# Edge network of a graph kernel by pairs of tiles: the row is transposed once, then multiplied out

### Which function is being tuned?

```python
def mlp2(x, w1, b1, w2, b2):
    return jax.nn.relu(x @ w1 + b1) @ w2 + b2

x_dst = tfn_features[edge_dst]                 # gathered rows, [E, 64]
wk = mlp2(edge_features, k_w1, k_b1, k_w2, k_b2)
wv = mlp2(edge_features, v_w1, v_b1, v_w2, v_b2)
# tensor_product(x_e, sh, w, C): sum over s of sh[:, s] * (x_e @ C[:, s, :]), times w; 9 values of s
k = tensor_product(x_dst, edge_sh, wk, Cqk).reshape(-1, 8, 16)
v = tensor_product(x_dst, edge_sh, wv, Cv).reshape(-1, 8, 16)
attn = jnp.einsum('ehd,ehd->eh', q[edge_src], k)
```

### What does the change do?

The tiles are handled two at a time. ScalarE writes each gathered row of x twice side by side (`x_twice`); TensorE transposes the doubled rows, two transposes for a pair; VectorE multiplies the transposed rows, read from PSUM, by rows of sh that a DMA has spread over the partitions (`sh_load`), and so writes the outer product in transposed form, 128x1280 for a pair. `xs_out`, `low_part`, `w_out` and `products` take a pair in one instruction. In turn n VectorE multiplies out pair n+2, splits pair n+1 and takes the products of pair n-1, while TensorE transposes pair n+2 and multiplies pair n, and ScalarE doubles pair n+3. The gathers of x wait for `x_twice`; the gathers of q, their order among those of x, and their wait for `q_times_k` are as before.

```diff
-        p8_sh = c.take(NT * S10)
-        p8_xg = [c.take(D) for _ in range(G)]
+        p8_sh = [c.take(XC * U * P) for _ in range(2)]
+        p8_x = c.take(G * D)
+        p8_xg = [p8_x[:, j * D:(j + 1) * D] for j in range(G)]
+        p8_xd = [c.take(4 * D) for _ in range(2)]
         p8_q = c.take(G * OK)
         p8_qg = [p8_q[:, j * OK:(j + 1) * OK] for j in range(G)]
-        p8_xs = [c.take(XC * P) for _ in range(4)]
+        p8_xs = [t[:, :, :].rearrange("p w d -> p (w d)")[:, 0:XC * 2 * P] for t in (agg, t1)]
...
+            def sh_load(h, block):
+
+                def both(table):
+                    for r in range(2):
+                        sp.dma_start(p8_sh[h][r * D:(r + 1) * D, :],
+                                     table[ds(block, 1), r, :, :].rearrange("o c e -> (o c e)").partition_broadcast(D)
+                                     ).then_inc(S(f"ld_sh{h}"), 16)
+                with sp.If(shuffled):
+                    both(o_a9)
+                with sp.Else():
+                    both(A["edge_attr_9_rows"])
...
+            def feed(it, first, last):
                 for h in range(2):
-                    sp.wait_ge(S("hid_mm"), it * 2 + h)
+                    if not (last and h == 1):
+                        sp.wait_ge(S("hid_mm"), it * 2 + (h + 1))
+                        hold(sp)
+                        att_load(1 - h, it * 2 + (h + 1))
+                    sp.wait_ge(S("xs_made"), it * 4 + 2 * h)
                     hold(sp)
-                    att_load(h, it * 2 + h)
-                    v_store(h, ds(it * G + (h * U - G), U), it * G + (h * U - G + U + 2))
-            for h in range(2):
-                v_store(h, slice(NT - G + h * U, NT - G + (h + 1) * U), NT - G + (h + 1) * U + 2)
+                    sh_load(h, it * 2 + h)
+                    if not (first and h == 0):
+                        v_store(1 - h, ds(it * G + (h * U - 3 * U), U), it * 4 + (2 * h - 2))
...
-                    pool.wait_ge(S("xs_made"), i + U)
+                    pool.wait_ge(S("x_twice"), (i - G + U) // 2)
                 for t in range(i, i + U):
                     pool.indirect_dma_start(out=p8_xg[t % G], out_offset=None, in_=d_x,
...
+            def xs_out(p, n):
+                act.wait_ge(S("xs_made"), n + 3)
+                act.wait_ge(S("tp_mm"), n + 1)
+                nc.scalar.activation(xh[p % 2][:, :], p8_xs[p % 2], ACT.Copy).then_inc(S("xt_out"), 1)
+
+            def x_twice(p, n, turn, first=False):
+                for t in range(2):
+                    act.wait_ge(S(f"g_x{2 * p + t}"), turn * 16 + (GX_BASE + 16))
+                if not first:
+                    act.wait_ge(S("xs_tr"), n - 1)
+                pair = p8_x[:, p * 2 * D:(p + 1) * 2 * D].rearrange("p (t d) -> p t d", d=D)
+                nc.scalar.activation(p8_xd[p % 2].rearrange("p (t r d) -> p t r d", t=2, r=2),
+                                     pair.unsqueeze(2).to_broadcast([P, 2, 2, D]), ACT.Copy).then_inc(S("x_twice"), 1)
+
+            def w_out(p, n):
+                act.wait_ge(S("w_mm"), n + 1)
+                act.wait_ge(S("kv_made"), n + 1)
+                nc.scalar.activation(p8_wk[p % 2], ps[:, 2 + p % 2, :], ACT.Copy).then_inc(S("w_out"), 1)
...
-                for j in range(G):
-                    if not (last and j == G - 1):
-                        xs_out(j + 1, it * G + (j + 1))
-                    if j == 0:
-                        att_high(1, it * 2 + 1, it)
-                    if j == 2:
-                        act.wait_ge(S("w_mm"), it * G + 1)
-                        hid_out(1, it * 2 + 1)
-                    if j == 4 and not last:
-                        att_high(0, it * 2 + 2, it + 1)
-                    if j == 6 and not last:
-                        act.wait_ge(S("w_mm"), it * G + U)
-                        hid_out(0, it * 2 + 2)
-                    w_out(j, it * G + j)
-
+                for p in range(G // 2):
+                    n = it * 4 + p
+                    if last and p == 3:
+                        continue
+                    xs_out(p + 1, n + 1)
+                    if not last:
+                        h = p // 2
+                        if p % 2 == 0:
+                            att_high(h, it * 2 + (h + 2), it + 1)
+                        else:
+                            hid_out(h, it * 2 + (h + 2))
+                    w_out(p + 1, n + 1)
+                    if p == 0:
+                        x_twice(3, n + 3, it)
+                    elif not last:
+                        x_twice(p - 1, n + 3, it + 1)
...
-            def outer(j, i, it):
-
-                dve.wait_ge(S(f"g_x{j}"), it * 16 + (16 * (WS // RM) + 16))
-                dve.wait_ge(S("xs_tr"), i + 1)
-                V.tensor_tensor(p8_xs[j % 4].rearrange("p (s d) -> p s d", d=D),
-                                p8_xg[j].unsqueeze(1).to_broadcast([P, S10, D]),
-                                p8_sh[:, ds(i * S10, S10)].unsqueeze(2).to_broadcast([P, S10, D]), ALU.mult
+
+            def outer(p, n, turn, again=True):
+
+                dve.wait_ge(S("xs_tr"), n + 1)
+                if again:
+                    dve.wait_ge(S("xl_made"), n - 1)
+                if p % 2 == 0:
+                    dve.wait_ge(S(f"ld_sh{p // 2}"), turn * 32 + 32)
+                at = p % 2 * 2 * P
+                V.tensor_tensor(p8_xs[p % 2].rearrange("p (c e) -> p c e", e=2 * P),
+                                ps[:, p % 2, 0:2 * P].unsqueeze(1).to_broadcast([P, XC, 2 * P]),
+                                p8_sh[p // 2].rearrange("p (c e) -> p c e", e=U * P)[:, :, at:at + 2 * P], ALU.mult
                                 ).then_inc(S("xs_made"), 1)
 
-            def low_part(j, i):
-
-                dve.wait_ge(S("xt_out"), i + 1)
-                dve.wait_ge(S("tp_mm"), i + 1)
-                V.tensor_tensor(xl[j % 2][:, :], psf[:, (j % 2) * 1024:(j % 2) * 1024 + XC * P],
-                                xh[j % 2][:, :].bitcast(f32), ALU.subtract).then_inc(S("xl_made"), 1)
-
-            def products(j, i, it, first):
-
-                dve.wait_ge(S("w_out"), i + 2)
-                if not first:
-                    dve.wait_ge(S(f"st_v{j // U}"), it * 16)
-                dve.wait_ge(S("tp_mm"), i + 3)
-                V.tensor_tensor(p8_kv[:, j * 2 * OK:(j + 1) * 2 * OK], ps[:, 6 + j % 2, 0:256], p8_wk[j % 2], ALU.mult
+            def low_part(p, n):
+
+                dve.wait_ge(S("xt_out"), n + 1)
+                dve.wait_ge(S("xs_made"), n + 3)
+                dve.wait_ge(S("tp_mm"), n + 1)
+                V.tensor_tensor(xl[p % 2][:, :], p8_xs[p % 2], xh[p % 2][:, :].bitcast(f32), ALU.subtract
+                                ).then_inc(S("xl_made"), 1)
+
+            def products(p, n, it, first):
+
+                dve.wait_ge(S("w_out"), n + 3)
+                if not first and p % 2 == 0:
+                    dve.wait_ge(S(f"st_v{p // 2}"), it * 16 + ST_V0 * (1 - p // 2))
+                dve.wait_ge(S("tp_mm"), n + 3)
+                V.tensor_tensor(p8_kv[:, p * 4 * OK:(p + 1) * 4 * OK], ps[:, 6 + p % 2, :], p8_wk[p % 2], ALU.mult
                                 ).then_inc(S("kv_made"), 1)
...
             def dve_tiles(it, first, last):
-                for j in range(G):
-                    i = it * G + j
-                    if j < G - 2:
-                        outer(j + 2, i + 2, it)
+                for p in range(G // 2):
+                    n = it * 4 + p
+                    i = it * G + 2 * p
+                    if p > 0:
+                        products(p - 1, n - 1, it, first)
+                    elif not first:
+                        products(3, n - 1, it - 1, False)
+                    if p < 2:
+                        outer(p + 2, n + 2, it)
                     elif not last:
-                        outer(j + 2 - G, i + 2, it + 1)
-                    if not (last and j == G - 1):
-                        low_part(j + 1, i + 1)
-                    if j == U:
+                        outer(p - 2, n + 2, it + 1)
+                    if not (last and p == 3):
+                        low_part(p + 1, n + 1)
+                    if not last:
+                        h = p // 2
+                        if p % 2 == 0:
+                            att_low(h, it * 2 + (h + 2))
+                    if p == 2:
                         q_times_k(0, i - U, it)
-                    elif j == 0 and not first:
+                    elif p == 0 and not first:
                         q_times_k(1, i - U, it - 1)
-                    if j == 1:
-                        att_low(1, it * 2 + 1)
-                    if j == 3:
-                        hid_low(1, it * 2 + 1)
-                    if j == 5 and not last:
-                        att_low(0, it * 2 + 2)
-                    if j == 7 and not last:
-                        hid_low(0, it * 2 + 2)
-                    products(j, i, it, first)
```

(222 more changed lines are left out.)

### What did one profiled run look like?

How to read it: one execution, slowest core, us unless ns; L and a number is a source line. 1 busy time by engine, 2 the same in 40 slices (tenths; PEclk the granted TensorE clock), 3 DMA queues, 4 the chain that set the end, 5 groups by cost and what they waited for, 6 DMA issues and landing times. The chain is left out here.

```text
span 4952.2 us, 103197 instructions
## 1 busy us (share of the span) xinstructions
PE 4088.1 (83%) x28704; PEld 3444.3 (70%) x28705; DVE 3686.6 (74%) x7911; ACT 1594.0 (32%) x3453; POOL 2691.4 (54%) x2501
## 2 busy tenths in 40 slices
PE   1887787777769779999999999999999922777767
PEld 0444444444449669999999999999999922556532
DVE  3477777777655469999999999999999965776631
ACT  0222222333314334444444444444444400000000
POOL 3577777777700057777777777777777700000000
PEclk9899999999969889999999999999999955988778
DMA  2111112222315343333322222222222223443235
GB/s 49 65 31 44 50 50 63 69 75 77 75 48 198 111 98 80 82 81 82 81 82 82 81 81 81 82 81 81 82 82 82 82 65 86 123 116 110 85 137 193
DMA packets 309247, 421.10 MB, mean 85 GB/s; under 512 B 68957, under 2 KB 199197, under 8 KB 302654
## 3 DMA queue, kind: packets, MB, share of 16 engines
q1 hardware_dynamic: 229726, 312.00, 19.4%
q0 software_dynamic: 79456, 108.36, 10.8%
HBM read 312.21 MB, written 107.92 MB: 85 GB/s over the span
## 5 line engine op out<-in xcount | busy, mean ns | idle before, releaser
L1422 PE MATMUL ps<-area 128*128 128x391 bf16 (+4 forms) x8706 | 1487.9, 310 | 389.2 <-DVE area L1053 187.2
L1422 PEld LDWEIGHTS ps<-area 128*128 128x128 bf16 (+1 forms) x8706 | 1025.7, 158 | 849.2 <-DVE area L1053 285.9
L673 POOL DMA_INDIRECT area<-d_x,src_t x784 | 850.9, 1085 | 556.9 <-DVEq L164 318.3
L656 POOL DMA_INDIRECT area<-d_xw,xwi_t x880 | 924.4, 1050 | 320.1 <-issue 226.7
L679 POOL DMA_INDIRECT area<-d_q,dst_t x784 | 874.9, 1116 | 244.8 <-issue 235.9
L1422 PE MATMUL ps<-c_a,xh 128*128 128x256 f32 x3920 | 966.0, 281 | 0.0
L762 ACT ACTIVATE xh<-ps 128x640 fp32r<-128x640 f32 x784 | 554.0, 707 | 1157.4 <-PE ps L1426 1042.7
L1426 PE MATMUL ps<-ident,area 128*128 128x128 f32 x4688 | 681.1, 276 | 252.5 <-DVE area L1024 69.5
L1422 PE MATMUL ps<-c_b,xh 128*128 128x256 f32 x3136 | 778.8, 281 | 0.0
L1422 PEld LDWEIGHTS ps<-c_a,xh 128*128 128x128 f32 x3920 | 739.6, 189 | 0.0
L1426 PEld LDWEIGHTS ps<-ident,area 128*128 128x128 f32 x4688 | 550.3, 144 | 260.1 <-DVE area L1024 69.8
(11 more groups left out here) (319 smaller groups left out, 4461.7 us busy)
## 6 DMA issues: line engine op xcount, KB each, us to landing
area<-d_adj SPq DMA_DIRECT2D x50, 1562.5 KB, 6.5
area<-d_v SPq DMA_DIRECT2D x220, 256.0 KB, 2.6
d_v<-area SPq DMA_DIRECT2D x197, 256.0 KB
area<-in_edge_attr SPq DMA_DIRECT2D x392, 128.0 KB
d_adj<-area SPq DMA_DIRECT2D x50, 782.0 KB, 3.3
area<-d_xw,xwi_t POOLq DMA_INDIRECT x880, 2.5
area<-d_x,src_t POOLq DMA_INDIRECT x784, 2.4
area<-d_q,dst_t POOLq DMA_INDIRECT x784, 2.8
```

The source lines that it names most:

```text
L656: pool.indirect_dma_start(out=p3_msg[i % RM], out_offset=None, in_=d_xw, in_offset=bass.IndirectOffsetOnAxis(ap=xwi_t[:, i:i + 1], axis=0) ...
L673: pool.indirect_dma_start(out=p8_xg[t % G], out_offset=None, in_=d_x, in_offset=bass.IndirectOffsetOnAxis(ap=src_t[:, t:t + 1], axis=0)).t ...
L1422: return nc.tensor.matmul(out, lhsT, rhs, start=start, stop=stop, **kw)
```

### How fast was the old version?

| what | value |
|---|---|
| time, median of 3 | 4950.23 us (4949.05 to 4954.08) |
| profiled execution | 4953.91 us, span 4952.2 us |
| TensorE matmul (PE) busy | 4088.1 us (83%) |
| TensorE weight load (PEld) busy | 3444.3 us (70%) |
| VectorE (DVE) busy | 3686.6 us (74%) |
| ScalarE (ACT) busy | 1594.0 us (32%) |
| GpSimd (POOL) busy | 2691.4 us (54%) |
| DMA, mean over the span | 85 GB/s |

### What did the forecast say?

TensorE bound the edge network before; after, a ring of waits would, its terms summing to 15.0 us a group against 11.3: 2,940 us for 196 groups, 730 more, so 5,680 us in all, range 5,480 to 5,900.

### Faster or slower?

The kernel now needs 35.2% more time.

The changed kernel takes 6690.5 us (6685.5 to 6698.0), the kernel before 4949.6 us beside it: ratio 1.352, 95% interval 1.349 to 1.354. The forecast was 5,680 us, 5,480 to 5,900: the direction was right, the size was not.

The account below looks back on a forecast made before the run.

Parts of the forecast that it names:

- a ring of waits: Edge network: q gathers wait for q_times_k, x gathers behind them, next q_times_k behind those; 15.0 us a group against 11.3.
- 2.4 us for the landing of the x gather: Term of the ring: the second x gather of a group takes 2.4 us until it lands.
- The prediction's sum for one round of the ring: Gathers, landing, doubling, transpose and hand-offs, outer product, split, att_low and q_times_k: 15.0 us a group of four tiles.
- these loads can lengthen the landing: Loads of spread sh, 1.3 MB a group, can lengthen the x gather's landing; no size given.
- four q gathers and one of x: Term of the ring on GpSimd: five gathers at 1.4 us each with the gap, 7.0 us a group.
- the steps from doubling to the next `q_times_k`: Ring terms: doubling 0.4 us, transpose and hand-offs 0.8 (an estimate), outer product and split 1.5 each, att_low 0.7.
- `q_times_k` with its hand-over: Last term of the ring: q_times_k takes 0.7 us a group.
- TensorE bound the kernel before: Edge network before: TensorE busy throughout, 2.82 us a tile, 2,209 us for 784 tiles.
- GpSimd had room beside it: Edge network: VectorE, GpSimd and ScalarE have room beside TensorE, which loses four of five transposes a tile.
- The prediction's other outcome: Ring never closes; VectorE binds at 5.1 us a pair, about 2,000 us for 392 pairs, near 4,740 us; faster: 0.10.

### Why was the forecast right in direction and wrong in size?

- **The main cause, named beforehand: a ring of waits.** GpSimd issues gathers in order. The q gathers of a group wait until `q_times_k` has used older rows; the x gathers of the next group stand behind them; after the change the outer product of those x rows stands ahead of the very next `q_times_k`. So every group of four tiles goes once round the ring, 20.3 us in the trace after the change against 11.3 us a group before. Shown by the edit that opens it: with the x gathers issued ahead of the q gathers and nothing else altered, the changed kernel took 4977 us instead of 6690.5.
- **The step that failed: 2.4 us for the landing of the x gather.** The prediction's sum for one round of the ring, 15.0 us, took the second x gather to land in the median time of the kernel before, which loads no sh a group. The change itself issues 1.31 MB of sh a group, 2 to 3 us ahead of the x gathers, and in the round that was read the landing took 6.8 us. The prediction said that these loads can lengthen the landing, and put that at nothing in its sum. By this round, 4.4 us over 196 groups are 860 of the 1,010 us by which the forecast of 5,680 was short. Shown twice: with the sh loads left out the changed kernel took 5774 us, and with the same loads issued after the two rows that the ring waits for had landed 5772 us; both are within the forecast range, at 15.4 us a group where the sum said 15.0. Of the slowdown the ring alone is thus about 810 us (5772 against 4965 for the kernel before beside it), and the collision of load and gather inside it 918 (6690 against 5772).
- **The remaining terms held.** In the same round four q gathers and one of x took 7.6 us (forecast 7.0), the steps from doubling to the next `q_times_k` 5.0 us (forecast 4.9: doubling 0.4, transposes 0.8, outer product and split 1.5 each, the low part of the edge attributes 0.7), `q_times_k` with its hand-over 1.0 (0.7). Together they are 0.9 us a round over the forecast, some 180 us.
- **That TensorE bound the kernel before held; that GpSimd had room beside it did not.** GpSimd's eight gathers a group and the 0.3 us between them filled the stretch there (627 us of gathers and 173 of gaps in 800). That looks like the bound; yet with the q gathers left out of the kernel before it took 4953 against 4961 us, and TensorE stayed busy throughout. TensorE set the pace, with GpSimd as full beside it, so taking work from TensorE alone left next to nothing to gain, as the 4977 us show.
- **The prediction's other outcome was wrong about who comes next.** It said that if GpSimd ran far enough ahead no ring would close, and VectorE would bind near 4,740 us. With the ring opened by the order of the gathers the kernel took 4977 us, because GpSimd's eight gathers a group, stretched to 1.12 us and 0.3 apart, need 11.4 us. With the q gathers left out as well it took 4667 us, 9.8 us a group with VectorE 0.97 busy and waiting for no other engine: only then did VectorE bind, at 4.9 us a pair where the forecast had 5.1. TensorE showed as busy throughout there too; what it would take by itself was not tried. Leaving out the sh loads instead gave 5030 us, so their traffic is not what holds it there.
- **The clock explains little of it.** TensorE's mean granted clock was 0.75 in the edge stage after the change and 1.00 before; where the ring and the q gathers were gone it was 1.00 again. In the round that was read it fell from its upper level, 1.00 (2.4 GHz), to its lower, 0.50 (1.2 GHz), while TensorE stood idle. Of TensorE's work only two transposes a round lie in the ring. They ran at 0.50, and from the end of the doubling to the outer product passed 0.95 us, against 0.8 in the forecast.

### What carries over to other kernels?

When a change moves a consumer earlier, follow every in-order queue behind it: a wait for a buffer's release that stands in front of another stream's request can close a ring, and its length is made of latencies that no engine's busy time shows. Price each latency with the transfers that the change itself starts next to it, and try to issue bulk loads right after the latency-bound ones have landed. Before counting on a gain from the engine that binds, check which engine has next to no pause left: here GpSimd took over at once.

### What did the runs show of the hardware?

A gather that GpSimd starts while VectorE runs an instruction with both inputs in SBUF ends no earlier than about 0.82 us after that instruction's end; otherwise it takes 0.94. In the kernel with the x gathers ahead and the sh loads kept, 2400 to 2800 us, the 104 gathers that started within such an instruction alone ended 0.81 to 0.84 us after it, and the 174 that started within none took 0.94 or 0.95. The timeline of the kernel with the x gathers ahead and no sh loads:

```profile
3004.96 0.94 POOL L698 DMA_INDIRECT area<-d_x,src_t  x1 [0.30 <-issue]
3006.21 2.09 POOL L698 DMA_INDIRECT area<-d_x,src_t  x1 [0.30 <-issue]
...
3011.10 2.19 POOL L707 DMA_INDIRECT area<-d_q,dst_t  x1 [0.30 <-issue]
...
3004.60 1.48 DVE L1198 TENSOR_TENSOR t<-ps,area 128x1280 f32<-128x1280 f32 x1
3006.00 1.48 DVE L1208 TENSOR_TENSOR xl<-agg,xh 128x1280 fp32r<-128x1280 f32 x1
...
3010.98 1.48 DVE L1208 TENSOR_TENSOR xl<-t,xh 128x1280 fp32r<-128x1280 f32 x1
```

The gather at 3004.96 starts within the outer product, which reads PSUM and SBUF: 0.94 us. Those at 3006.21 and 3011.10 start within the split, which reads SBUF twice: they end at 3008.30 and 3013.29, each 0.82 to 0.83 us after it (3007.48, 3012.46). The 2.25 us that the last q gather of a group took in the kernel after the change, started at 4009.90, is the same: the split ran from 4009.85 to 4011.33, the gather ended at 4012.15. The change moved the outer product's input from SBUF to PSUM, the split's from PSUM to SBUF, and made the latter 1.48 us long. The Trainium skill, "SBUF — State Buffer", section "Who interferes with whom", says that a VectorE instruction with two SBUF inputs contends with a GpSimd instruction that reads SBUF. The trace agrees, with 2.1 to 2.3 us for these three gathers, whose row numbers lie in SBUF, in place of 0.94.

A load of 1.31 MB issued 2 to 3 us ahead of a 128-row gather took its landing from 2.5 to 6.8 us, in the round shown until the burst of transfers around it was over. Why the gather has to wait so long in the DMA engines was not tried.
